# Graph network with four residual layers on one core: another order for the opening of the count loop, the loads and the attention columns

## What was changed

- The parts of h begin after quad 0 and not after quad 2: the first four come one after each of quads 0 to 3, the other 28 are spread over quads 4 to 28. The three warm-up matmuls behind each of quads 0 and 1 go, and the last group of the warm-up list with them.
- For that, the first 128 columns of `xT` are loaded ahead of `W0`, `W0` comes in two halves with a semaphore each, and the diffusion weights `dw` come later; ScalarE waits for them only before the first `h_upper`.
- ScalarE writes its first one-hot (quad 2) as soon as its distances are there; it no longer zeroes tile 4 of `c32`, which goes to GpSimd; it still writes the late keys in the loop, but `id16` and `sel` behind its last eviction in the loop.
- The attention columns of quads 28 to 30 come as single matmuls, two after each window of quads 29 to 31, in place of the fills.
- The product with counts of which some do not fit the short format (a branch that these inputs do not take) becomes a loop in the program.
- Banks are exchanged: the first two transposes write to banks 4 and 5, the warm-up to bank 3.

What is left out below passes one more step of a semaphore chain in layer 3 (`lim_in` becomes the fourth step of `lim_a`) and reads the transposed keys from bank 5.

```diff
--- before.py
+++ after.py
@@ -46,15 +46,15 @@
 KEYS = NT * (NQ - 1 + (NQ - 1) // 4 + WIN0)
 RING = 5
 LOOK = 3
-H_FROM = 2
+H_FIRST, H_FROM = KT, 4
 H_TO = 29
 LO_TURN = 16
-WARM = (9, 3, 6, 3)
-FILL_FROM, FILL = 29, (1, 6)
-COLUMNS_AT = {28: (0,), 29: (1,), 30: (2,)}
+WARM = (9, 3, 6)
+COLUMNS_FROM, PIECES = 29, 2
+FILL = 6
 H_BANKS = (2, 3, 4, 5, 2, 3, 4, 5)
 XT_NODES = ((0, P), (P, HALF), (HALF, N))
-ZERO_ACT, ZERO_POOL = 5, 6
+ZERO_ACT, ZERO_POOL = 4, 6
 F_LO_AFTER = 2
 KEYS0 = 144
 LEFT_GROUP = 48
@@ -308,11 +308,14 @@
             return H_BANKS[t]
 
         def h_parts(q):
+            if q < H_FIRST:
+                return (q,)
+
             def upto(i):
-                return NT * KT * sum(27 + window(j) for j in range(H_FROM, i)) // sum(
+                return H_FIRST + (NT * KT - H_FIRST) * sum(27 + window(j) for j in range(H_FROM, i)) // sum(
                     27 + window(j) for j in range(H_FROM, H_TO))
 
-            return range(upto(q), upto(q + 1)) if H_FROM <= q < H_TO else ()
+            return tuple(range(upto(q), upto(q + 1))) if H_FROM <= q < H_TO else ()
 
         def h_quad(t):
             return min(q for q in range(NQ) if KT * t + KT - 1 in h_parts(q))
@@ -331,9 +334,12 @@
             sp.dma_start(e_src, src.rearrange("(g e) -> g e", e=GROUP)).then_inc(S["edges"], 16)
             sp.dma_start(first_i[:, 0, :], dst.rearrange("(a g e) -> a g e", a=1, e=GROUP)[:, :, 0],
                          allow_slow_non_contiguous=True).then_inc(S["edges"], 16)
-            sp.dma_start(dwb[:], dw.rearrange("(a d) -> a d", a=1).broadcast_to([P, STEPS + 1])).then_inc(S["dw_in"], 16)
-            sp.dma_start(w0raw, W0.rearrange("(k p) n -> p k n", p=P)).then_inc(S["w_in0"], 16)
-            for i, (n0, n1) in enumerate(XT_NODES):
+            sp.dma_start(xT32[:, :, 0:P], xT.rearrange("(k p) n -> p k n", p=P)[:, :, 0:P]).then_inc(S["xT_in0"], 16)
+            for k in range(0, KT, 2):
+                sp.dma_start(w0raw[:, k:k + 2, :], W0.rearrange("(k p) n -> p k n", p=P)[:, k:k + 2, :]).then_inc(S[f"w_in0_{k}"], 16)
+            for i, (n0, n1) in enumerate(XT_NODES[1:], 1):
+                if i == 2:
+                    sp.dma_start(dwb[:], dw.rearrange("(a d) -> a d", a=1).broadcast_to([P, STEPS + 1])).then_inc(S["dw_in"], 16)
                 sp.dma_start(xT32[:, :, n0:n1], xT.rearrange("(k p) n -> p k n", p=P)[:, :, n0:n1]).then_inc(S[f"xT_in{i}"], 16)
             sp.dma_start(w3t, W3T.rearrange("(k p) n -> p k n", p=P)).then_inc(S["w_in5"], 16)
             sp.dma_start(xcur[:], x.rearrange("(t p) d -> p t d", p=P)).then_inc(S["x_in"], 16)
@@ -491,7 +497,7 @@
             zeros(0, F_LO_AFTER)
             act.wait_ge(S["prep"], LO_IN)
             copy(f_lo, i_lo).then_inc(S["f_lo_in"], 1)
-            zeros(F_LO_AFTER, 2 * F_LO_AFTER)
+            zeros(F_LO_AFTER, ZERO_ACT)
 
             def split_hi(n, name, raw):
                 act.wait_ge(S[f"w_in{n}"], 16)
@@ -500,8 +506,8 @@
                 copy(ws[:, SLOT[name], 0], raw).then_inc(S["w_hi"], 1)
 
             act.wait_ge(S["tr"], 1)
-            act.activation(lo16[:], by_chunk(ps[:, 2, 0:E // P]), ACT.Copy, bias=1.0).then_inc(S["nslo_in"], 1)
-            copy(nslo[:], by_chunk(ps[:, 2, 0:E // P]), -1.0).then_inc(S["nslo_in"], 1)
+            act.activation(lo16[:], by_chunk(ps[:, 4, 0:E // P]), ACT.Copy, bias=1.0).then_inc(S["nslo_in"], 1)
+            copy(nslo[:], by_chunk(ps[:, 4, 0:E // P]), -1.0).then_inc(S["nslo_in"], 1)
             act.wait_ge(S["nslo_in"], 2)
             act.wait_ge(S["const_ready"], 4)
             mine = [q for q in range(NQ) if lo_by_act(q)]
@@ -526,32 +532,40 @@
                 copy(cur[:, 0, 0, t, :], ps[:, h_bank(t), :]).then_inc(S["h_hi"], 1)
                 copy(acc[:, t, :], ps[:, h_bank(t), :], dwb[:, 0:1]).then_inc(S["acc0"], 1)
 
-            def constants():
+            def keys_late():
 
                 for k0, k1 in ((KEYS0, 2 * KEYS0), (2 * KEYS0, KEYS)):
                     act.activation(iota_rep[:, k0:k1, :], iota_rep[:, 0:k1 - k0, :], ACT.Copy, bias=float(k0)).then_inc(S["keys_late"], 1)
+
+            def constants():
+
                 copy(id16[:], id32[:]).then_inc(S["const16"], 1)
                 copy(sel[:], id32[0:H, 0:H + 1].unsqueeze(2).broadcast_to([H, H + 1, P])).then_inc(S["const16"], 1)
 
             tiles_up = 0
-            act.wait_ge(S["dw_in"], 16)
             distances(0)
-            zeros(2 * F_LO_AFTER, ZERO_ACT)
+            lo_hots(0)
+            distances(1)
             for i, q in enumerate(mine):
-                if i + 1 < len(mine):
+                if 0 < i < len(mine) - 1:
                     distances(i + 1)
-                lo_hots(i)
+                if i:
+                    lo_hots(i)
                 if i == 2:
-                    constants()
+                    keys_late()
                 if mine[i - 1] <= FAR_QUAD < q:
                     act.wait_ge(S["tr"], 3)
                     act.activation(far, by_chunk(ps[:, 5, 0:E // P]), ACT.Copy, bias=-1.0).then_inc(S["far_in"], 1)
                 if tiles_up < NT - 1 and h_quad(tiles_up) + 3 <= q:
+                    if tiles_up == 0:
+                        act.wait_ge(S["dw_in"], 16)
                     h_upper(tiles_up)
                     tiles_up += 1
 
             for t in range(tiles_up, NT - 1):
                 h_upper(t)
+
+            constants()
 
             def cast_left(j):
                 copy(cst[:, j:j + 2, 0:HALF], c32[:, j:j + 2, 0:HALF]).then_inc(S["cst_left"], 1)
@@ -811,19 +825,19 @@
             def warm(n):
 
                 for _ in range(n):
-                    mm(ps[:, 4, :], blank[:, 0:P], blank, start=True, stop=True)
+                    mm(ps[:, 3, :], blank[:, 0:P], blank, start=True, stop=True)
 
             pe.wait_ge(S["blank_in"], 1)
             warm(WARM[0])
             pe.wait_ge(S["const_ready"], 4)
             pe.wait_ge(S["f_lo_in"], 1)
             for c in range(NC):
-                ins = pe.transpose(ps[:, 2, c * NG:(c + 1) * NG], f_lo[:, c * P:(c + 1) * P], id32[0:NG, 0:NG])
+                ins = pe.transpose(ps[:, 4, c * NG:(c + 1) * NG], f_lo[:, c * P:(c + 1) * P], id32[0:NG, 0:NG])
             ins.then_inc(S["tr"], 1)
             warm(WARM[1])
             pe.wait_ge(S["prep"], F_KEY_IN)
             for c in range(NC):
-                ins = pe.transpose(ps[:, 3, c * NG:(c + 1) * NG], f_key[:, c * P:(c + 1) * P], id32[0:NG, 0:NG])
+                ins = pe.transpose(ps[:, 5, c * NG:(c + 1) * NG], f_key[:, c * P:(c + 1) * P], id32[0:NG, 0:NG])
             ins.then_inc(S["tr"], 1)
             warm(WARM[2])
 
@@ -835,6 +849,10 @@
 
             def h_part(t, k):
 
+                if k == 0 and t == 0:
+                    pe.wait_ge(S["xT_in0"], 16)
+                if k % 2 == 0 and t == 0:
+                    pe.wait_ge(S[f"w_in0_{k}"], 16)
                 if k == 0 and t == 1:
                     pe.wait_ge(S["xT_in1"], 16)
                 if k == 0 and t == 2:
@@ -870,25 +888,23 @@
                                  hot_key[:, r, w % 2 * NC * n:(w % 2 + 1) * NC * n].rearrange("p (k c) -> p k c", c=NC)[:, :, c % NC],
                                  start=c % NC == 0, stop=c % NC == NC - 1)
                     ins.then_inc(S["win_done"], 1)
-                    if q >= FILL_FROM:
-                        fill(FILL[0])
+                    if q >= COLUMNS_FROM:
+                        p0 = (w - 2 * COLUMNS_FROM) * PIECES
+                        for i in range(p0, p0 + PIECES):
+                            attention_piece(i // KT, i % KT)
 
             def far_columns():
+                pe.wait_ge(S["nslo_in"], 2)
+                pe.wait_ge(S["key_in"], 1)
                 pe.wait_ge(S["idx_far"], 2)
                 for c in range(NC):
                     pe.transpose(ps[:, 5, c * NG:(c + 1) * NG], f_far[:, c * P:(c + 1) * P], id32[0:NG, 0:NG])
                 pe.transpose(ps[0:1, 4, 0:NG], far_at[0:NG, 0:1], id32[0:NG, 0:NG]).then_inc(S["tr"], 1)
 
-            def attention_columns(k):
-
-                pe.wait_ge(S["w_in5"], 16)
-                pe.wait_ge(S["small_in"], SMALL)
-                pe.wait_ge(S["h_lo"], 5)
-                pe.wait_ge(S["acc0"], 5)
-                for j in range(KT):
-                    ins = mm(ps[:, 2, k * 64:k * 64 + VCOL + H], w3t[:, j, k * P:(k + 1) * P], abT[:, j, :],
-                             start=j == 0, stop=j == KT - 1)
-                if k == KT - 1:
+            def attention_piece(k, j):
+                ins = mm(ps[:, 2, k * 64:k * 64 + VCOL + H], w3t[:, j, k * P:(k + 1) * P], abT[:, j, :],
+                         start=j == 0, stop=j == KT - 1)
+                if k == KT - 1 and j == KT - 1:
                     ins.then_inc(S["wa_done"], 1)
 
             def attention_bias():
@@ -900,23 +916,16 @@
                 ins.then_inc(S["wa_done"], 1)
 
             for q in range(NQ):
-                if q == FILL_FROM:
```

(54 more changed lines are left out.)

## What the kernel has to compute

```python
E, N, D = 16384, 1024, 512
h = x @ W + b                                   # layer 0: diffusion
adj = zeros(N, N); adj[row, col] = 1; adj[col, row] = 1; adj = adj + eye(N)
adj = adj / maximum(adj.sum(axis=1, keepdims=True), 1)
out = dw[0] * h;  cur = h
for i in range(3):
    cur = adj @ cur;  out = out + dw[i + 1] * cur
x = layernorm(x + relu(out))
x = layernorm(x + segment_sum(x[src], dst) @ W1.T + b1)           # layer 1
x = layernorm(x + x @ wc + mean_by_src((x @ wn)[dst]) + bias)     # layer 2
# layer 3: attention of 8 heads, softmax over the edges of each target
s = leaky_relu(Wx[dst] @ a_w[h, :64] + Wx[src] @ a_w[h, 64:] + a_b[h], 0.2)
x = layernorm(x + concat_h(segment_sum(softmax(s) * Wx[src], dst)))
```

## The kernel as it stood

| | |
|---|---|
| time, median of 3 runs | 383.8 us (383.74 to 384.11) |
| the profiled execution's own time | 383.57 us |
| span in the trace | 381.7 us |
| mean granted TensorE clock | 0.993 of full speed |
| TensorE (PE) busy | 368.6 us, 97% of the span |
| VectorE (DVE) busy | 276.7 us, 72% |
| ScalarE (ACT) busy | 235.9 us, 62% |
| GpSimd (POOL) busy | 99.0 us, 26% |
| chain that ended last | PE 92%, ACT 3%, DVE 3%, issue 1% |
| the parts of h, L848 on PE | 32.6 us in 64 matmuls, mean 606 ns of one |

### One profiled run, no edit

The page is one execution under the profiler, slowest core; times in us unless marked ns, Lnnn a source line. Parts: engine busy times, 40 slices in busy tenths (PEclk is TensorE's granted clock), DMA queues, the critical chain, the costliest instruction groups (busy, mean ns, idle before and its releaser), DMA issues.

```text
span 381.7 us, 7740 instructions
## 1 busy us (share of the span) xinstructions
PE 368.6 (97%) x2740; PEld 217.1 (57%) x2740; DVE 276.7 (72%) x604; ACT 235.9 (62%) x404; POOL 99.0 (26%) x89
## 2 busy tenths in 40 slices
PE   8799999999999999999999999999999999999990
PEld 3355585444444444444444444444558889999990
DVE  7799989469986772216755445554895979999995
ACT  8999867678522445222751111468876999999445
POOL 3003000099700468000990000367300000112200
PEclk9999999999999999999999999999999999999997
DMA  5970060032000000000442000033203112210006
GB/s 164 385 239 0 3 201 21 2 125 95 2 0 0 1 2 3 0 2 0 83 93 46 0 0 2 18 79 79 46 2 116 57 55 94 76 58 3 2 5 222
DMA packets 27975, 22.70 MB, mean 59 GB/s; under 512 B 19553, under 2 KB 20769, under 8 KB 27937
## 3 DMA queue, kind: packets, MB, share of 16 engines
q1 hardware_dynamic: 27072, 19.06, 16.7%
q10 hardware_dynamic: 864, 3.15, 2.3%
HBM read 15.87 MB, written 2.13 MB: 47 GB/s over the span
## 4 chain that ended last, share of the span: by engine, by line
PE 92%; ACT 3%; DVE 3%; issue 1%; DVEq 0%; POOL 0%; POOLq 0%
PE ps L801 22%; PE ps L1207 14%; PE ps L1147 8%; PE ps L1048 7%; PE ps L1089 7%; PE ps L1011 7%; PE ps L1002 7%; PE ps L848 6%; PE ps L992 4%; PE ps L977 4%; PE ps L869 3%; ACT cts L513 2%; PE ps L924 1%; PE ps L889 1%; ACT cts L521 1%
## 5 line engine op out<-in xcount | busy, mean ns | idle before, releaser
L801 PE MATMUL ps<-big,xTs 128*128 128x512 f16 x384 | 84.3, 379 | 0.0
L801 PEld LDWEIGHTS ps<-big,xTs 128*128 128x128 f16 (+1 forms) x384 | 37.0, 98 | 43.4
L711 ACT ACTIVATE big<-big,uvt 128x1024 bf16<-128x1024 f32 x55 | 58.8, 1149 | 0.0
L611 ACT ACTIVATE big<-xcur,nmr,rstd (+1 forms) x24 | 19.5, 814 | 33.5 <-DVE nmr L1504 33.5
L447 POOL TENSOR_TENSOR big<-xcur,big x16 | 18.5, 1157 | 60.1 <-ACT xcur L612 59.2
L848 PE MATMUL ps<-big,xTs 128*128 128x512 f32 x64 | 32.6, 606 | 0.0
L481 ACT ACTIVATE big<-ps 128x512 f16<-128x512 f32 (+1 forms) x16 | 9.4, 587 | 33.3 <-PE ps L801 30.9
L1147 PE MATMUL ps<-big,cst 128*128 128x260 f16 x256 | 29.8, 275 | 0.0
L464 POOL TENSOR_TENSOR xcur<-xcur,c 128x512 f32<-128x512 f32 x6 | 7.5, 1250 | 83.4 <-DVE c L1707 83.4
L1048 PE MATMUL ps<-cst,big 128*128 128x512 f16 x128 | 27.8, 379 | 0.1
L1011 PE MATMUL ps<-big,adj 128*128 128x512 f16 x128 | 27.9, 379 | 0.0
(11 more groups left out here) (228 smaller groups left out, 713.3 us busy)
## 6 DMA issues: line engine op xcount, KB each, us to landing
big<-u_rows ACTq DMA_DIRECT2D x6, 512.0 KB, 3.6
xcur<-in_x SPq DMA_DIRECT2D x1, 2048.0 KB, 17.1
out<-xcur SPq DMA_DIRECT2D x8, 256.0 KB, 2.2
big<-in_W SPq DMA_DIRECT2D x1, 1024.0 KB, 6.1
xTs<-in_xT SPq DMA_DIRECT2D x1, 1024.0 KB, 10.2
big<-in_W3T SPq DMA_DIRECT2D x1, 1024.0 KB, 13.0
xTs<-in_W1T SPq DMA_DIRECT2D x1, 1024.0 KB, 5.4
xTs<-in_wc SPq DMA_DIRECT2D x1, 1024.0 KB, 8.2
```

What stands on the lines that cost most here:

```text
L711: act.activation(above[:, a % AHEAD, :], uf[:, h % 2], ACT.Relu, scale=BIG, bias=vb[:, j, h:h + 1]).then_inc(S["above_in"], 1)
L801: return mm(bank, lhs(k)[a], rhs(k)[b], start=start and k == 0 and n == 0, stop=stop and k == KT - 1 and n == 2)
```

## Measured

About level: a run takes 0.44% less time than it did.

| | before | after |
|---|---|---|
| time, median | 383.77 us (383.66 to 384.11) | 382.02 us (381.70 to 382.67) |
| ratio after to before | | 0.9956, 95% interval 0.9946 to 0.9967 |
| the profiled execution's own time | 383.57 us | 382.41 us |
| span in the trace | 381.7 us | 380.6 us |
| first addition of a window starts | 9.48 us | 10.49 us |

The kernel is 1.75 us faster. The six times of the kernel after fall in two groups, 381.70 to 381.77 and 382.27 to 382.67 us, and the profiled execution belongs to the later one. All times of places in the kernel after are therefore those of a run that gained 1.2 us, not 2.0. In this run the last ScalarE instruction starts 1.4 us ahead, and from its end to the end of the span 3.5 us pass in place of 3.2, so that 0.3 us are lost again at the very end.

What follows compares the result with a forecast made beforehand. ScalarE's one-hots bound the count loop to about 18.5 us, then VectorE and nearly TensorE to 50 us. Quad 8 starting 1.0 us earlier plus 1.2 us less idle time gives 2.2 us, so 381.6 us, range 380.7 to 382.9.

Steps and rivals of the forecast that it cites:

- VectorE limits the middle of the loop: Count loop, about 22 to 50 us: VectorE has no gap; its idle time is 0.8 us before and 0.9 us after.
- Quad 8 starts 1.0 us earlier: Opening, up to about 18.5 us: ScalarE sheds 2.2 us ahead of quad 8's one-hot; earlier evictions take some 1.2 us back.
- The idle time that goes is 1.2 us: VectorE's idle time at 18.5 to 22 and 50 to 55 us: 1.2 of 1.7 us counted as gained.
- Everything behind the loop shifts unchanged: After the count loop: all later work moves by the loop's gain, nothing added or lost, since TensorE is full there.
- The constants land where ScalarE is idle: ScalarE's two constants (0.20 and 1.05 us) move to where it has 1.9 us free in 5.
- The strongest way to the other side: Opening: h waits for W0's first half, holding quads 1 to 4; GpSimd's zeroing slows VectorE; 384.7 us; chance of slower 0.07.

## Afterwards

### Why the prediction was right in time and partly wrong in its sum

The main cause of the measured gain is that the opening was reordered, with the parts of h two quads ahead, so that VectorE, which is full from 22 to 50 us, waits less for TensorE around that stretch. With the change's opening and looped body but the old columns, the kernel took 381.70 us against 383.9 before (ratio 0.9943, interval 0.9925 to 0.9960), which is all of the gain of the whole change (382.02 against 383.77; 0.9956, interval 0.9946 to 0.9967). The looped body alone brought 0.42 us (383.32 against 383.74; interval 0.9980 to 0.9999), so some 2.2 - 0.4 = 1.8 us are the opening's, by difference.

1. **VectorE limits the middle of the loop, and what it waits for at both ends is the gain.** Right. It was busy for all 15.00 us from 30 to 45 us before and after, and from the 36th to the 58th addition of a window the two kernels took the same 18.03 us. Its waits for the windows' products fell from 3.1 to 1.7 us up to 60 us.

2. **Quad 8 starts 1.0 us earlier, because ScalarE has less to do.** Wrong. In the trace of the whole change it started 0.4 us later (18.94 us, before 18.54). Two delays ate the 1.0 us. The first, the slow warm-up matmuls on TensorE, is not the same in every run: with the whole change but a straight body in the untaken branch, the traced run had them quick (nine in 2.29 us, in place of 3.70), the chain went into quad 8 through ScalarE's one-hot, as forecast, and quad 8 started at 18.18 us, 0.4 us earlier than before. The second was in both traces and is the step that the forecast had wrong: it moved the zeroing of a tile from ScalarE to GpSimd and gave it no price. GpSimd's zeroing grew from 0.94 to 1.79 us, VectorE's masking of the sources, which begins during it, from 0.28 to 1.05 us, and ScalarE got its sources 0.8 us later (5.23 us, before 4.44). With one tile back on ScalarE the masking took 0.28 us again, and with a second zeroing in the kernel before, the VectorE operation that met it went to 1.11 us and ended with it. The Trainium skill, SBUF — State Buffer, section "SBUF: two separate sides", describes a port pair that GpSimd and some forms of VectorE instruction share: whichever starts first holds it for its whole instruction, and the other blocks. By that rule VectorE's instruction cannot end before GpSimd's, and these traces agree (5.19 us after 5.04). VectorE's own fp32 zeroing ran beside GpSimd's in the same stretch and was not held (1.76 us in both kernels). The forecast named the stall only in its sentence on the other side.

3. **The idle time that goes is 1.2 us.** Right in kind, somewhat small in size: from the start of quad 8 to the first diffusion product the kernel before took 39.0 us and the one after 37.5, so 1.5 us went (1.8 in the trace with the quick warm-up). VectorE's idle time fell by 0.64 us at 18.5 to 22 us and by 0.59 us at 50 to 55 us. But what acts at the end does not add up: there VectorE took 5.16 us from the 58th to the 63rd addition before, and 4.4 us with the columns in twos alone, with the new opening alone and with both. The columns in twos bring 0.9 us where the opening is the old one (382.45 us with both columns and looped body, 383.32 with the looped body alone). With the new opening, which takes two parts of h out of TensorE's full stretch, they bring nothing that shows: 382.02 us with them and 381.70 without, with intervals that overlap.

4. **Everything behind the loop shifts unchanged.** Wrong, and this is a term that the sum left out. The jump over the straight body for large counts, which these inputs never enter, cost 0.13 us of issue time in the kernel before, and the looped body alone brought 0.42 us. In every trace with the straight body 85.5 us passed from the first diffusion product to the product with counts, in every one with the looped body 85.2, so 0.3 us of the gain of the whole change stand there. In other layouts the cost is larger: with only the columns changed the kernel took 386.35 us and stood 2.07 us four matmuls behind the jump, and with the straight body put back into the whole change it took 382.98 us and stood 0.13 and 0.60 us. The columns look like a loss of 2.4 us if they are tried alone, and they are a gain of 0.9 us beside the looped body. The Trainium skill, Runtime: NRT & Kernel Launch, section "Instruction fetch mechanics", says that instructions stream in blocks of 16 KiB and that a taken branch whose target is not loaded has to fetch it; in both kernels that stood, one block of instructions of about 16 KB moved 2.4 to 2.5 us before TensorE went on (142.8 and 145.33 us, 141.5 and 143.85 us), which agrees. It is not proof: in the kernel before such a block moved at 143.5 us, and TensorE did not stand behind it. TensorE ran four and ten matmuls before it stood; what it still held at the jump was not measured.

5. **The constants land where ScalarE is idle.** Right in effect, not in place. The forecast had ScalarE's free 1.9 us at 50 to 55 us in view; they ran at 45.7 to 47.0 us and used up the idle time ahead of ScalarE's next eviction (0.18 us, before 1.41), and the last addition was not later for it.

6. **The strongest way to the other side.** Half of it happened. GpSimd's zeroing did slow VectorE's preparation by 0.78 us. The wait for the first half of `W0` was hidden behind that; where the masking was short again it showed with 0.49 us. Neither turned the result, since the delay at the first addition, 1.0 us in this trace, was made good by the 36th addition. For the 384.7 us named there, no sum was given.

So the time, 382.02 us against 381.6 forecast, is in part luck. In the traced run of the whole change the 1.0 us ahead of quad 8 became a loss of 0.4, the 1.2 us behind it became 1.5, the jump brought 0.3 that the sum left out, and 0.3 were lost after the last ScalarE instruction; the errors cancel in part. In the trace with the quick warm-up the first two terms were 0.4 and 1.8 us, and their sum at the first diffusion product, 2.1 us, comes close to the forecast 2.2.

What stays open: how much of the opening's 1.8 us belongs to ScalarE's new order and how much to the earlier parts of h, and what exactly separates the two groups of times, 381.7 and 382.3 to 382.7 us. Two traces with the same loop differ by 1.0 us at the first diffusion product (55.4 and 56.4 us), and there the same warm-up matmuls took 2.29 and 3.70 us, but this alone does not give the two groups: 1.0 us less than the traced 382.41 us is 381.4, and none of the six runs was under 381.70. With tile 4 zeroed by ScalarE again, a traced run of 381.73 us was 0.33 us ahead of the traced run of the whole change at the first diffusion product, and gained as much again after the last ScalarE instruction (3.1 us to the end of the span, in place of 3.5). No trace of a faster run of the whole change was taken.

### What to carry to other kernels

Work that moves from one engine to GpSimd can have a price on VectorE as long as the two overlap: look which VectorE instruction runs at that time and who waits for it. A body that is never entered can still cost where the program jumps over it, and the cost can change with the instructions added or taken ahead of it (0.13 to about 2.2 us here), so a change tried alone can look slower for a reason 85 us away; look for issue time behind each branch before the change is judged. When one engine is full in the middle of a stage, count its idle time at both ends, and count it once for all the edits that remove it. One trace is one run: where a place in it is later than it should be, compare the engine's first instructions with those of another trace before the change is blamed.

### What the runs showed of the hardware that was not expected

- A GpSimd zeroing of 128x2048 fp32 (1.79 us) held a VectorE integer operation on 64x256 from 0.28 to 1.05 us; one of 1.05 us held a subtraction on 64x256 from 0.34 to 1.11 us. A VectorE zeroing of 128x2048 fp32 took 1.76 us beside either.
- A jump over straight code cost TensorE 0.13 us, 0.73 us and about 2.2 us in three layouts of the same branch, and nothing visible when the body was a loop. These are the issue times; from the first diffusion product to the last group of attention products the same three kernels took 0.3, 1.0 and 2.5 us longer than those with the looped body (312.4 us). The kernel with the longest stall also scattered most, 384.62 to 388.82 us.
- Most of the first nine warm-up matmuls started 0.43 us apart, which is 512 columns at the 1.2 GHz level, and how long this went on differed between executions: in one trace it was over before the tenth matmul, where three took 0.82 us, and in the trace of the change three took 1.46 us and the next six 2.24 us, in place of 1.47 at the 2.4 GHz level. The profile's granted clock reads 1.00 in all of these stretches, so it shows in the durations alone. TensorE had been idle for 0.57 us ahead of the slow group and for 0.89 us ahead of the fast one, so the gap does not explain it. The Trainium skill, TensorE: Matmul & The Clock Gate, Part 1, says that the moment of the rise varies from run to run; these traces agree.
